# Warming products of TensorE on one partition of the identity in place of 128

## What was changed

`keep_warm` reads the first row of the identity (one partition, 128 columns) as both operands. The number of products, their places, their columns and the PSUM they write stay as they were.

```diff
             for _ in range(n):
-                pe.matmul(bk[:, 0:P], ident[:, :], ident[:, :], start=True, stop=True)
+                pe.matmul(bk[:, 0:P], ident[0:1, :], ident[0:1, :], start=True, stop=True)
```

## The program it belongs to

```python
def _layernorm(x, axis=-1, eps=1e-05):
    m = jnp.mean(x, axis=axis, keepdims=True)
    v = jnp.var(x, axis=axis, keepdims=True)
    return (x - m) / jnp.sqrt(v + eps)
...
    x = x + _L0_xattn_ref(_layernorm(x, axis=-1), ctx_1024, ...)   # 16 heads of 64
    x = x + _L0_ffn_ref(_layernorm(x, axis=-1), ...)               # 7 routed experts and a shared one
    x = x + _L1_xattn_ref(_layernorm(x, axis=-1), ctx_1024, ...)   # 16 heads of 8
    x = x + _L1_ffn_ref(_layernorm(x, axis=-1), ...)               # 16 experts that choose their tokens
    x = x + _L2_xattn_ref(ctx_1024, _layernorm(x, axis=-1))        # dynamic time warping, 256 x 256
    x = x + _L2_ffn_ref(_layernorm(x, axis=-1), ...)               # top 2 of 8 experts
    x = x + _L3_xattn_ref(_layernorm(x, axis=-1), ctx_1024, ...)   # 16 heads of 8
    x = x + _L3_ffn_ref(_layernorm(x, axis=-1), ...)               # ternary weights
```

## The kernel as it stood

| | |
|---|---|
| time, median of 3 runs | 352.99 us (352.29 to 373.06) |
| the profiled execution's own time | 352.57 us |
| span of its slowest core | 350.8 us |
| spans of the 8 cores | 343.2 to 350.8 us |
| PE busy, share of the span | 69% |
| DVE busy, share of the span | 62% |
| warming products, PE busy | 52.7 us in 352 passes |
| warming products, share of the chain that ended last | 8.8% |

### Its profile

How to read it: one execution, slowest core, us unless ns; L and a number is a source line. 1 busy time by engine, 2 the same in 40 slices (tenths; PEclk the granted TensorE clock), 3 DMA queues, 4 the chain that set the end, 5 groups by cost and what they waited for, 6 DMA issues and landing times.

```text
span 350.8 us, 5571 instructions; the slowest of 8 cores (343.2 to 350.8 us)
## 1 busy us (share of the span) xinstructions
PE 242.9 (69%) x1825; PEld 197.4 (56%) x1825; DVE 217.3 (62%) x1125; ACT 98.3 (28%) x288; POOL 26.7 (8%) x67
## 2 busy tenths in 40 slices
PE   4989999999999998889960000000350679899972
PEld 3676659799899776786950000000340258899751
DVE  0446753555333675474376999999998886433554
ACT  0438760522211778423333000000000001221560
POOL 2000001000003520101102000000000000001500
PEclk9899999999999999999875555555575558888995
DMA  6999999200005900000000000000100000000000
GB/s 175 288 354 262 277 344 293 50 2 0 0 2 142 319 20 2 1 2 0 3 2 10 18 7 0 1 0 5 27 12 0 0 1 2 0 3 0 0 3 7
DMA packets 11999, 23.09 MB, mean 66 GB/s; under 512 B 3385, under 2 KB 5569, under 8 KB 11586
## 3 DMA queue, kind: packets, MB, share of 16 engines
q1 hardware_dynamic: 11970, 22.73, 21.6%
HBM read 22.04 MB, written 0.07 MB: 63 GB/s over the span
## 4 chain that ended last, share of the span: by engine, by line
PE 52%; DVE 32%; issue 7%; ACT 4%; DMA 2%; POOL 2%; SPq 0%; POOLq 0%; DVEq 0%; ACTq 0%
PE bank L293 9%; PE bank L663 7%; DVE arena L1177 7%; DVE best L1173 6%; PE bank L351 6%; DVE best L1167 5%; PE bank L649 4%; PE bank L362 4%; DVE arena L1348 3%; PE bank L558 3%; PE bank L1451 3%; PE bank L1440 2%; PE bank L381 2%; ACT probs L436 2%; DMA arena<-w_wk 2%
## 5 line engine op out<-in xcount | busy, mean ns | idle before, releaser
L293 PE MATMUL bank<-ident 128*128 128x128 f32 x352 | 52.7, 310 | 71.6 <-DVE arena L1177 69.5
L293 PEld LDWEIGHTS bank<-ident 128*128 128x128 f32 x352 | 49.3, 222 | 73.2 <-issue 69.9
L351 PE MATMUL bank<-work 128*128 128x256 f32 (+1 forms) x160 | 32.0, 392 | 0.1
L1167 DVE TENSOR_TENSOR best<-arena 64x16 f32<-64x16 f32 x158 | 26.7, 169 | 7.9 <-DMA arena<-arena 2.1
L663 PE MATMUL bank<-xnT,arena 128*128 128x256 f32 x128 | 29.2, 381 | 0.6 <-DVE work L730 0.6
L1177 DVE TENSOR_TENSOR_SCAN arena<-best,arena 64x17 f32<-64x17 f32 x158 | 29.2, 185 | 0.1
L436 ACT ACTIVATE probs<-logit,nmx 128x256 f32<-128x256 f32 x48 | 24.0, 501 | 17.2 <-DVE nmx L475 17.2
L286 POOL TENSOR_TENSOR rstd<-ve,neghalf 128x2 f32<-128x2 f32 (+1 forms) x8 | 5.2, 646 | 279.2 <-DVE ve L277 279.2
L351 PEld LDWEIGHTS bank<-work 128*128 128x128 f32 (+1 forms) x160 | 23.2, 189 | 5.6 <-issue 3.1
L663 PEld LDWEIGHTS bank<-xnT,arena 128*128 128x128 f32 x128 | 23.7, 190 | 4.0 <-DVE work L730 1.0
L362 PE MATMUL bank<-ident,probs 128*128 128x128 f32 x160 | 22.9, 279 | 4.2 <-ACT probs L436 2.6
(11 more groups left out here) (290 smaller groups left out, 406.8 us busy)
## 6 DMA issues: line engine op xcount, KB each, us to landing
arena<-w_g SPq DMA_DIRECT2D x1, 2176.0 KB, 12.8
arena<-w_u SPq DMA_DIRECT2D x1, 2176.0 KB, 19.8
arena<-w_d SPq DMA_DIRECT2D x1, 2176.0 KB, 23.7
arena<-w_w SPq DMA_DIRECT2D x1, 2048.0 KB, 18.2
arena<-w_gate SPq DMA_DIRECT2D x1, 1792.0 KB, 12.6
arena<-w_up SPq DMA_DIRECT2D x1, 1792.0 KB, 17.2
arena<-w_wk SPq DMA_DIRECT2D x1, 512.0 KB, 6.7
arena<-w_wv SPq DMA_DIRECT2D x1, 512.0 KB, 7.2
```

The lines of the kernel that those rows point to most:

```text
L293: pe.matmul(bk[:, 0:P], ident[:, :], ident[:, :], start=True, stop=True)
L351: last = pe.matmul(scores_at[u % 4][:, n * S:(n + 1) * S], qh, kh, start=True, stop=True)
L1167: dve.tensor_tensor(best[:, s % 2, 1:BW], cost3[:, s, 1:BW], cost3[:, s, 0:W], ALU.min).then_inc(sm_["best_ready"], 1)
```

## On the chip

Run time went up by 8.5%.

The kernel took 383.1 us (380.5 to 384.0), against 353 us before: 1.085 times as long, 95% interval 1.076 to 1.095. The forecast was 352 us, with a range of 346 to 366. A granted clock of 1.00 is the upper of TensorE's two levels, 2.4 GHz, and 0.50 the lower, 1.2 GHz; in some rows a core stands at 0.81, between the two. A span is the time from a core's first instruction to its last.

A forecast was written before the change was run, and what follows sets the result against it. Where the change acts, TensorE was taken to mostly wait, with VectorE and the layer norms setting the end. Direct saving about zero and the clock held: 353 less 1 us for plainer data made 352 us, range 346 to 366.

The forecast's parts named there:

- a pass costs the same with one partition as with 128: Single passes on TensorE: 270 ns with one partition against 275 with 128, so the direct saving is about zero.
- the clock is still woken and held by one-partition products: Gaps filled by warming products: the clock is expected to hold; time within 2% has chance 0.62.
- products that load 32 of the 128 weight columns: Between 160 and 165 us: most passes load 32 columns while the clock stays at 1.00, so a partly used array counts as busy.
- plainer data in the warming products: Late in the kernel: less switching could put off the 0.81 level, for at most 7.6 us, counted as 1 us.
- The way to the other side: Work behind each gap: one-partition products do not count, so it starts at half clock; 14 us, 367 us; slower by over 2% 0.28.
- 5 among the layer-1 experts: At 145 to 163 us: work starting at half clock costs about 5 us.
- 3 in layer 3: At 318 to 330 us: work starting at half clock costs 3 us.
- The term behind the alignment: After 286 us: real and warming groups plus 3 us, longer warming ahead 1 us more, expert products behind 2.
- costed mostly as free: Gaps where TensorE waits: warming products cost the path time only where they outlast the wait, above all after the alignment.

## Looking back

### Why the prediction was wrong

The main cause: a warming product that reads one partition does not keep TensorE's clock up, although the profile shows the engine as busy. With the warming products reading 128 partitions that are zero but for one 1, so that they write the very same results, the kernel took 347.6 us; with one partition it took 383.1 us. The granted clock of core 7 between 160 and 165 us was 1.00 in the former and 0.50 in the latter, with TensorE busy for 5.00 of 5.00 us in both.

Step by step:

- That a pass costs the same with one partition as with 128 was right. Real passes kept their 270 ns with one partition and 275 ns with 128 at full clock, and the shortest warming pass went from 272 to 268 ns. Nothing is saved at the pass itself.
- That the clock is still woken and held by one-partition products was the step that failed, and with it the forecast of 352 us. It rested on products that load 32 of the 128 weight columns and run at a clock of 1.00. The prediction itself called this weak evidence, since it bears on columns and not on partitions, but made it the likeliest case. On partitions the runs say the contrary: warming products that read one partition of all ones gave 378.3 us and those that read 64 partitions of the identity 361.7 us, both with a clock at 0.50 in stretches where 128 partitions had kept 1.00.
- That plainer data in the warming products might put off the clock level of 0.81, at which six of the eight cores stood late in the kernel before, got 1 us in the sum. Core 7 of the changed kernel shows 0.50 and then 1.00 behind the alignment and not 0.81, but lost far more by the 0.50. No run shows such a gain. With nearly empty warming products on 128 partitions the kernel took 347.6 us, with the clock of core 7 at 1.00 there, but with the identity it took as little as 346.5 us beside them; and with the warming products left out altogether four cores still read 0.81 between 310 and 315 us.
- The way to the other side that it named, half clock because one-partition products do not count, was the right mechanism, priced too low: 14 us, of which 6 behind the alignment, 5 among the layer-1 experts and 3 in layer 3, which made 367 us and lay outside its own range. Between cores that ran at 1.00 where the clock was up, 344.6 us with 128 nearly empty partitions and 378.7 us with one, it was 34.1 us. (The times themselves differ by 30, 383.1 less 353, as the 353 us were set by cores at 0.81.) The term behind the alignment came out about right in total: 6.2 us, 2.9 from the first look-up of the alignment to the layer norm behind it and 3.3 in the layer-2 experts. The layer-1 experts took 10.3 us and layer 3 5.2 us. Two places had no term at all: 8.2 us in the layer-1 attention, and 3.2 us in the middle of the time warping, where 38 warming passes stand between its two halves. Another 1.1 us came ahead of these.
- The missing part of that price is the queue of the warming products. They were costed mostly as free, since they fill waits. At half clock they outlast the waits, and TensorE takes its products in order. Their busy time went from 50.3 us (nearly empty tile, 128 partitions) to 70.5 us, and their share of the chain that ended last from 7.7% of 344.6 us to 16.5% of 378.7 us, or from 27 to 62 us. With them left out the span was 353.0 us: their absence costs 8.4 us, their presence on one partition 34.1 us. Real work that runs slower explains little of the 25.7 us between, as the real passes took 223.6 us of TensorE with one-partition warming products and 220.4 us with none. In the main it is the warming products' own stay on TensorE, ahead of real products that then start later.

The Trainium skill, on the page "TensorE: Matmul & The Clock Gate", section "What's actually happening", has the clock set by how busy TensorE has been recently, with the throttled state as the default. The trace agrees as to the default: core 7 of the changed kernel reads 0.50 from 245 to 270 us, in the alignment, while TensorE is idle. As to busy, the measurement decides: a full busy share in the profile (5.00 of 5.00 us) went with 0.50 or with 1.00, by the number of partitions that the warming products read.

### What to carry to other kernels

Give warming products full operands: of the 1, 64 and 128 partitions tried here only 128 held the clock in all of the gaps compared, and their data could be zero but for one 1. Judge them by the granted clock of the stretch behind them, not by the busy share that they give TensorE. A warming product that fails to warm is worse than none, since it stands in the queue at half clock ahead of the work: against warming products on 128 partitions, leaving them out cost 8.4 us and the failing ones 34.1 us.

### What the runs showed of the hardware that was not expected

One-partition products are no help in waking the clock, and they put the waking off. Behind the alignment the clock rose, with them as well as without any, only while the real expert products ran, which read all 128 partitions. Counted from the alignment's last look-up these products started 15.1 us later with one-partition warming products ahead of them and 10.5 us later with none.

The level of 0.81 is granted to pairs of cores rather than to a whole die: in the profile of the kernel before, cores 2 and 3 had mean clocks of 0.847 and 0.849 and the other two cores of their die, 0 and 1, 0.815 and 0.811. Without warming products it was again pairs, now on both dies: between 310 and 315 us cores 0, 1, 6 and 7 read 0.81 and cores 2 to 5 1.00.
